# A two-block kernel on one core: the head-pair loop of its attention rolled up, one wait of GpSimd dropped, one VectorE step moved behind a copy

## The chip, the cores and the metric

One core of a Trainium2 chip runs the whole program. The metric is the device time of one execution in microseconds (us). The engines work side by side and meet through semaphores: TensorE (PE; its weight loads are shown apart as PEld), VectorE (DVE), ScalarE (ACT), GpSimd (POOL) and SyncE (SP), which issues the DMAs.

## The reference

Two transformer blocks over x of shape (4, 1024, 128), each an attention part and a feed-forward part, with modulated layer norms and gated residuals. The change lies in the attention of the second block and in that block's feed-forward, which is computed beside it:

```python
# second block, attention: 16 heads of 64, causal, 1024 rows per batch
q, k = einsum('qdh,bcd->bhcq', Q, x) * sq, einsum('qdh,bcd->bhcq', K, x) * sq
v    = einsum('vdh,bcd->bhcv', V, x) * sv
p    = softmax(where(causal, einsum('bhcq,bhCq->bhcC', q, k) / 64, -inf))
z    = einsum('dvh,bhcv->bcd', W, einsum('bhcC,bhCv->bhcv', p, v)) * (sqrt(2) / 16)
# second block, feed-forward: every operand is rounded to FP4 in blocks of 16
gate, up = fp4_linear(x, w_gate), fp4_linear(x, w_up)     # 128 -> 352
out      = fp4_linear(silu(gate) * up, w_down)            # 352 -> 128
```

## The kernel before, in words

The program goes through the first block's attention (a retention, up to about 250 us), routing and experts (to about 690 us), and then the second block's attention (about 690 to 1950 us), with a short end. Each engine has its own hand-written instruction order; there is no planner. In some stages of the first block an engine's batches or chunks run in a hardware loop (`Fori`), whose waits compare semaphores with registers; the second block's attention is written out: `batches` and `pairs_of_batch` are Python loops, so each of its 32 head pairs has instructions of its own on PE, ACT and DVE.

A batch has 8 pairs of heads (`AP = 8`), p = 0 to 7. Within a pair each engine runs its `pair(n, p, parity, prev, next_turn, tile)` over 8 steps (`TB = 8`), one per block of 128 query rows. In step i PE forms the scores of row block i for both heads (`scores_of`, L1377), turns the probabilities of block i-1 (`turn_probs`, L1417), and multiplies the values of block i-2 (`values_of`, L1393). DVE takes masked row maxima out of the scores (`masked_max`, L1792), ACT the exponentials (L990); DVE and ACT copy the turned probabilities (L539, L537). Step 7's tail runs in the next pair.

Woven into the steps are:

- the projections of the next pair (`project_next`, in steps 0, 1 and 2): PE computes six pieces m = 0 to 5 (q and k: L1342; v: L1345), ACT copies the even ones out, DVE the odd ones (`take_projection`, L559). In step 2 these are m = 4 and m = 5, the two halves of v. The last pair of a batch has none (`next_turn` is None).
- the feed-forward of one 128-row tile of the batch before (`tile = p - 1`; nothing in batch 0, nothing in pair 0). Step 1: PE the gate (`gate_tile`, L1485), ACT its tanh (L1040). Step 2: DVE multiplies both (`gate_tile` of DVE, L1859, in PSUM bank 7, `FFN_BANK`), then PE writes the up product into the same bank (`up_tile`, L1489), for which it waits for DVE's `h["gated"]`. Steps 3 to 7: DVE rounds the hidden row to FP4 (L1865, L465 to L482).
- the softmax's denominators of the pair before: PE turns their inverses in step 2 (L1361), ACT copies them in step 3, SP sends them out and back in broadcast form (L683, L687), and POOL multiplies the pair's values by them (`scale_values`, L806, four pieces of 128x256). Before each pair but the last two of a batch, POOL also waits for `a["max"]` of pair p + 2, that is, until DVE has begun that pair.

PE's order in step 2 is: scores, turn, values, turn, project m = 4 and m = 5, `up_tile`, `turn_inverses`. DVE's order in step 2 is: two masked maxima, the copy of a turned block, `gate_tile`, then the copy of m = 5.

Of the kernel before, what the change touches and what calls it, by code (L numbers as in the profile page):

```python
# [21 lines left out]
TB = T // P  # L22
# [18 lines left out]
AP = AH // 2  # L41
# [7 lines left out]
ONE = 1  # L49
# [22 lines left out]
def block_model_kernel(nc, io, out):  # L72
    ctx = ExitStack()
    with ctx:
# [3 lines left out]
        def sems(prefix, names):  # L78
            return {n: sem(prefix + n) for n in names.split()}
# [171 lines left out]
        def rcst(name):  # L251
# [25 lines left out]
        a = sems("a_", "xn xnT hT w0 w1 wz proj q_sb k_sb v_sb s max exp inv inv_T inv_sb bc_out bc scaled pT t0_sb t1_sb pv y z "  # L277
                       "delta x bn mv")
# [22 lines left out]
        def bank(n):  # L301
            return banks[:, n, :]

        def apart(eng):

            eng.sem_inc(kept_apart, 1)
# [193 lines left out]
        def measure_group(dve, sg, n, b, g):  # L500

            for k in range(GT):
                dve.bn_stats(tile_stats[:, GT * g + k, :], x[:, ds(TB * b + GT * g + k, 1), :]).then_inc(sg["bn"], 1)
            dve.wait_ge(sg["bn"], ONE + GT * n + GT)
            apart(dve)
            for k in range(GT):
                dve.bn_aggr(tile_meanvar[:, GT * g + k, :], tile_stats[:, GT * g + k, :]).then_inc(sg["mv"], 1)
            if g == NG - 1:
                keep_stats(dve, sg, b)
# [17 lines left out]
        def take_turned(eng, n, i, hh, prev):  # L527

            for q in range(1 + i // GT):
                w = min(GW, (i + 1) * P - q * GW)  # L530
                eng.wait_ge(a["pT"], turned(n, i, hh, q))
                if q == 0:

                    eng.wait_ge(a["pv"], ONE + TB * n + i - 1 + (i == 0 and not prev))
                to, frm = probsT[:, 2 * (i % 2) + hh, q * GW:q * GW + w], bank(turn_bank(i, hh, q))[:, 0:w]
                if hh == 0:
                    eng.activation(to, frm, ACT.Copy).then_inc(a["t0_sb"], 1)  # L537
                else:
                    eng.tensor_copy(to, frm).then_inc(a["t1_sb"], 1)  # L539
# [9 lines left out]
        def take_projection(eng, n, parity, m, frm):  # L549

            name, g = PROJECTIONS[m]
            eng.wait_ge(a["proj"], ONE + len(PROJECTIONS) * n + m + 1)
            to = {"q": q_pair[:, parity, g * GW:(g + 1) * GW], "k": k_pair[:, parity, g * GW:(g + 1) * GW],
                  "v": v_pair[:, parity, g * GT:(g + 1) * GT, :].rearrange("p t v -> p (t v)")}[name]
            if m in TAKEN_BY_SCALAR:

                eng.activation(to, bank(frm), ACT.Copy, scale=1.0 / (2 * AD) if name == "q" else 1.0).then_inc(a[name + "_sb"], 1)  # L557
            else:
                eng.tensor_copy(to, bank(frm)).then_inc(a[name + "_sb"], 1)  # L559
# [14 lines left out]
        def pairs_of_batch(eng, b, pair):  # L574

            pair(AP * b, 0, 0, False, 0, None)
            for p in range(1, AP):
                pair(AP * b + p, p, p % 2, True, (p + 1) // 2 if p + 1 < AP else None, p - 1)  # L580


        @block.sync
# [142 lines left out]
        def _(pool):  # L726
# [68 lines left out]
            def scale_values(b):  # L795

                for p in range(AP):
                    pool.wait_ge(a["bc"], ONE + 32 * (AP * b + p + 1))
                    if p < AP - 2:

                        pool.wait_ge(a["max"], ONE + 2 * TB * (AP * b + p + 2) + 1)
                    for part in range(4):
                        cols = slice(part * GW // 2, (part + 1) * GW // 2)
                        if part % 2 == 0:
                            pool.wait_ge(a["y"], ONE + 2 * (AP * b + p) + part // 2 + 1)
                        pool.tensor_tensor(yT[:, p, cols], yT[:, p, cols], scale_y[:, cols], ALU.mult).then_inc(a["scaled"], 1)  # L806
# [799 lines left out]
        def _(dve):  # L1606
# [174 lines left out]
            def attention_batch(b, first, next_b):  # L1781

                def masked_max(n, step, hh, prev):

                    u, w = 2 * step + hh, (step + 1) * P
                    dve.wait_ge(a["s"], ONE + 2 * TB * n + u + 1)
                    if step >= 2:
                        dve.wait_ge(a["pT"], turned(n, step - 2, hh, (step - 2) // GT))
                    elif prev:
                        dve.wait_ge(a["pT"], turned(n - 1, step + TB - 2, hh, 1))  # L1790
                    apart(dve)
                    dve.tensor_tensor_reduce(out=probs[:, 2 * (step % 2) + hh, 0:w],  # L1792
                                             in0=banks[:, 2 * hh:2 * hh + 2, :].rearrange("p n t -> p (n t)")[:, 0:w],
                                             in1=mask_row[:, T - w:T], scale=-1.0, scalar=BIG, op0=ALU.add, op1=ALU.min,
                                             accum_out=neg_max[:, u:u + 1]).then_inc(a["max"], 1)

                def invert(n, parity):

                    dve.wait_ge(a["exp"], ONE + 2 * TB * n + 2 * TB)
                    dve.wait_ge(a["inv_T"], ONE + n)  # L1800
                    dve.reciprocal(inv_den, denom[:, parity, :]).then_inc(a["inv"], 1)

                def pair(n, p, parity, prev, next_turn, tile):
                    for step in range(TB):
                        for hh in range(2):
                            masked_max(n, step, hh, prev)
                        if step:
                            take_turned(dve, n, step - 1, 1, prev)
                        elif prev:
                            take_turned(dve, n - 1, TB - 1, 1, True)  # L1810
                            invert(n - 1, 1 - parity)
                        if not first and not prev and step < NG:
                            apart(dve)
                            measure_group(dve, a, NG * (b - 1) + step, b - 1, step)
                        if tile is not None and not first and step == 2:
                            gate_tile(TB * (b - 1) + tile)
                        if next_turn is not None:
                            for m in AHEAD.get(step, ()):
                                if m not in TAKEN_BY_SCALAR:
                                    if m == 5 and prev:  # L1820
                                        dve.wait_ge(a["pv"], ONE + TB * n)
                                    take_projection(dve, n + 1, 1 - parity, m, AHEAD_BANKS[m % 2])
                        elif next_b is not None and step in (GT - 1, GT):
                            norm_group(dve, 2, a, next_b, step - GT + 1)
                        if tile is not None and not first:
                            m = TB * (b - 1) + tile
                            if step == 3:
                                dve.wait_ge(a["inv_sb"], ONE + n)
                                hidden_tile(m)
                            if step == 4:  # L1830
                                quantise_magic(dve, hidden_chain, t_hidden, FI)
                            if step == 5:
                                quantise_hidden_tile(m)
                        if not first:
                            if step == 6:
                                scale_rows_tile(TB * (b - 1) + p, p)
                            if step == 7:
                                quantise_rows_tile(TB * (b - 1) + p, p)
                        if tile is not None and not first and step == 7:
                            update_tile(m, tile)  # L1840
                    if next_turn is None:
                        take_turned(dve, n, TB - 1, 1, True)
                        invert(n, parity)
                        if next_b is not None:
                            first_pair(next_b)
# [11 lines left out]
                def gate_tile(m):  # L1857
                    dve.wait_ge(h["tanh"], ONE + m + 1)
                    dve.scalar_tensor_tensor(out=t_gated, in0=t_tanh, scalar=1.0, in1=bank(FFN_BANK)[:, 0:FI],  # L1859
                                             op0=ALU.add, op1=ALU.mult).then_inc(h["gated"], 1)  # L1860
# [72 lines left out]
                else:  # L1933
                    m = TB * b - 1
# [154 lines left out]
```

## Time and profile before

| | |
|---|---|
| median of 3 runs | 2020.54 us (2019.23 to 2026.31) |
| the profiled execution's own time | 2020.54 us |
| its span, first to last instruction | 2018.7 us (1.84 us lie around it) |
| PE busy | 1821.1 us, 90% of the span |
| DVE, ACT, POOL busy | 64%, 53%, 14% |
| granted TensorE clock, mean | 0.950 |

A pair of batches 1 to 3 takes 37.09 us. Times in rows are microseconds from the span's start, unless the row says ns. In a row of the timeline the bracket tells how long the engine had been idle before, and who ended that. L12 is line 12 of the kernel. "DVEq", "PEldq" are the sequencers of those engines, which run register and semaphore instructions.

### The profile page before, as it was taken

To read this page: it belongs to the slowest core of one execution; us is meant where nothing else is said; L and a number is where in the kernel's file an instruction comes from. 1 tells how busy PE (TensorE), PEld (TensorE's weight loads), DVE (VectorE), ACT (ScalarE), POOL (GpSimd) and SP (SyncE) were. 2 spreads that over 40 slices of the span, in tenths; PEclk is the share of its full clock that TensorE was granted. 3 is DMA by queue.
4 is the path that set the end of the run, shared out by engine and by line. 5 is a ranking of instruction groups with operands and counts; after the bars stand their busy time and mean duration, and the time that the engine had idled before them with its cause. 6 is when DMAs were issued, how large, how long until landed. Compare 5 with 4: busy or idle time off the path is not lost.

```text
span 2018.7 us, 38627 instructions
## 1 busy us (share of the span) xinstructions
PE 1821.1 (90%) x13137; PEld 1103.9 (55%) x13137; DVE 1286.7 (64%) x3168; ACT 1075.4 (53%) x2212; POOL 279.2 (14%) x341
## 2 busy tenths in 40 slices
PE   5888852599999899999999999899999999999976
PEld 3555531122222266666766667676666676667664
DVE  5677788333333356565667677567767757677768
ACT  2333321587887566566466566445656636566621
POOL 2444523100000000101120101120010120001110
PEclk8999956799999899999999999999999999999986
DMA  3000059978999001010100010101001010010100
GB/s 113 1 0 0 1 96 147 144 86 100 112 111 108 29 6 30 16 30 20 26 16 16 16 30 16 26 16 30 16 16 30 16 26 16 16 30 16 30 12 21
DMA packets 79177, 80.16 MB, mean 40 GB/s; under 512 B 5944, under 2 KB 59708, under 8 KB 78893
## 3 DMA queue, kind: packets, MB, share of 16 engines
q1 hardware_dynamic: 79021, 78.09, 24.1%
q8 instruction: 97, 1.59, 0.3%
q14 instruction: 59, 0.48, 0.1%
HBM read 70.06 MB, written 7.60 MB: 38 GB/s over the span
## 4 chain that ended last, share of the span: by engine, by line
PE 74%; issue 11%; DVE 7%; ACT 2%; DMA 2%; POOL 2%; SPq 1%; ACTq 0%; DVEq 0%; POOLq 0%; PEldq 0%
PE banks L1417 16%; PE banks L1377 16%; PE banks L1393 14%; PE banks L1342 6%; PE banks L1252 5%; PE banks L1261 5%; PE banks L1345 3%; PE banks L1530 3%; ACT arena L946 2%; DMA parts_dram<-arena 1%; PE banks L1284 1%; POOL arena L779 1%; PE banks L1500 1%; PE banks L1489 1%; PE banks L1485 1%
## 5 line engine op out<-in xcount | busy, mean ns | idle before, releaser
L1792 DVE CUSTOM_DVE_ANT_0 arena<-banks,mod_rows 128x640 f32<-128x640 f32 (+7 forms) x512 | 368.7, 755 | 137.1 <-PE banks L1377 120.7
L990 ACT ACTIVATE arena<-arena 128x640 f32<-128x640 f32 (+7 forms) x512 | 392.5, 770 | 64.2 <-DVE arena L1792 60.4
L1417 PE MATMUL banks<-const,arena 128*128 128x128 f32 x2304 | 362.9, 285 | 1.8 <-DVE arena L539 0.5
L1377 PE MATMUL banks<-arena 64*128 64x512 f32 (+3 forms) x1536 | 337.5, 517 | 5.3 <-DVE arena L1792 4.5
L1417 PEld LDWEIGHTS banks<-const,arena 128*128 128x128 f32 x2304 | 245.8, 141 | 157.7 <-issue 148.2
L537 ACT ACTIVATE arena<-banks 128x512 f32<-128x512 f32 (+3 forms) x384 | 174.5, 489 | 272.9 <-PE banks L1417 272.9
L1393 PE MATMUL banks<-arena 128*64 128x128 f32 x4608 | 308.1, 278 | 1.8 <-DVE arena L539 1.5
L946 ACT ACTIVATE arena<-banks 128x1024 f32<-128x1024 f32 x256 | 248.2, 1021 | 54.4 <-PE banks L1252 51.2
L1393 PEld LDWEIGHTS banks<-arena 128*64 128x64 f32 x4608 | 246.5, 136 | 43.5 <-issue 40.6
L539 DVE COPY arena<-banks 128x512 f32<-128x512 f32 (+3 forms) x384 | 201.8, 553 | 100.3 <-PE banks L1417 96.5
L806 POOL TENSOR_TENSOR arena<-arena,mod_rows 128x256 f32<-128x256 f32 x128 | 89.9, 735 | 1057.7 <-DVE arena L1792 567.4
L1748 DVE SCALAR_TENSOR_TENSOR arena<-banks,const,arena 128x512 f32 (+1 forms) x128 | 95.8, 750 | 202.6 <-PE banks L1261 200.3
L1377 PEld LDWEIGHTS banks<-arena 64*128 64x128 f32 x1536 | 152.0, 185 | 132.6 <-issue 98.0
L1252 PE MATMUL banks<-arena 99*128 (+1 forms) x512 | 145.9, 388 | 6.7 <-PEq L1242 2.1
L559 DVE COPY arena<-banks 128x512 f32<-128x512 f32 x96 | 66.3, 691 | 113.4 <-PE banks L1342 78.8
L1261 PE MATMUL banks<-arena 128*32 128x512 f32 x1024 | 137.2, 608 | 0.5 <-ACT arena L946 0.5
L1342 PE MATMUL banks<-arena 128*128 128x512 f32 x256 | 123.0, 606 | 3.3 <-issue 2.2
L1252 PEld LDWEIGHTS banks<-arena 99*128 99x128 bf16 x512 | 34.1, 98 | 152.3 <-ACT arena L946 80.2
L990 ACT ACTIVATION_READ_ACCUMULATOR arena<-arena 128x1 f32 x512 | 97.3, 190 | 0.0
L557 ACT ACTIVATE arena<-banks 128x512 f32<-128x512 f32 x96 | 57.1, 595 | 58.0 <-PE banks L1342 53.3
L1223 PE MATMUL banks<-const,arena 128*128 128x128 f32 x32 | 8.6, 434 | 66.8 <-POOL arena L447 66.8
L1342 PEld LDWEIGHTS banks<-arena 128*128 128x128 f32 x256 | 46.2, 199 | 38.7 <-issue 36.1
(199 smaller groups left out, 2006.2 us busy)
## 6 DMA issues: line engine op xcount, KB each, us to landing
arena<-wT_dram SPq DMA_DIRECT2D x128, 256.0 KB, 18.2
mod_rows<-inv_dram SPq DMA_DIRECT2D x64, 256.0 KB, 4.2
arena<-in_qkv SPq DMA_DIRECT2D x34, 192.0 KB, 4.2
arena<-parts_dram SPq DMA_DIRECT2D x48, 128.0 KB, 5.5
parts_dram<-arena SPq DMA_DIRECT2D x8, 384.0 KB, 8.5
x<-in_x SPq DMA_DIRECT2D x4, 512.0 KB, 9.0
wT_dram<-arena SPq DMA_DIRECT2D x8, 256.0 KB, 4.6
arena<-in_r_const SPq DMA_DIRECT2D x1, 1536.0 KB, 6.4
```

The source lines that it names most:

```text
L537: eng.activation(to, frm, ACT.Copy).then_inc(a["t0_sb"], 1)
L539: eng.tensor_copy(to, frm).then_inc(a["t1_sb"], 1)
L946: act.activation(hidden[:, u, :], banks[:, 2 * (u % 2):2 * (u % 2) + 2, :].rearrange("p n t -> p (n t)"), ACT.Gelu).then_inc(e["gelu"], 1)
L990: act.activation(row, row, ACT.Exp, bias=neg_max[:, u:u + 1], scale=-1.0, accum_out=denom[:, parity, u:u + 1]).then_inc(a["exp"], 1)
L1252: last = pe.matmul(bank(2 * (u % 2) + n), w1_stack[0:KST, pair * P:(pair + 1) * P], stack_flat[0:KST, ds(cj, 1), :].rearrange("k o t -> k ...
L1261: last = pe.matmul(bank(4 + half)[32 * n:32 * n + 32, :], w2_pairs[:, 4 * half + n, :], hidden[:, 2 * half + n // 2, n % 2 * GW:(n % 2 + 1 ...
L1342: last = pe.matmul(bank(to), w_qkv[:, parity, which, :], hT[:, g, :], start=True, stop=True)
L1377: last = pe.matmul(bank(2 * hh + at // GW)[:, 0:w], q_pair[head, parity, i * P:(i + 1) * P], k_pair[head, parity, at:at + w], start=True, ...
L1393: last = pe.matmul(bank(6)[hh * AD:(hh + 1) * AD, i % GT * P:(i % GT + 1) * P], v_pair[:, parity, kk, hh * AD:(hh + 1) * AD], probsT[:, 2 ...
L1417: last = pe.transpose(bank(turn_bank(i, hh, q))[:, kk % GT * P:(kk % GT + 1) * P], probs[:, 2 * (i % 2) + hh, kk * P:(kk + 1) * P], ident)
L1748: dve.scalar_tensor_tensor(out=slot, in0=bank(4 + half), scalar=cst("b2")[:, half:half + 1], in1=slot, op0=ALU.add, op1=ALU.mult).then_inc ...
L1792: dve.tensor_tensor_reduce(out=probs[:, 2 * (step % 2) + hh, 0:w], in0=banks[:, 2 * hh:2 * hh + 2, :].rearrange("p n t -> p (n t)")[:, 0:w ...
```

## The change

The six middle pairs of each batch become a hardware loop on PE, ACT and DVE: three iterations of two pairs, with the counter in a register, so that waits and some addresses depend on it. POOL no longer waits for pair p + 2 before it scales pair p. DVE's `gate_tile` in step 2 now comes behind the copy of m = 5 where there is one.

```diff
             pair(AP * b, 0, 0, False, 0, None)
-            for p in range(1, AP):
-                pair(AP * b + p, p, p % 2, True, (p + 1) // 2 if p + 1 < AP else None, p - 1)
+            with eng.Fori(0, AP // 2 - 1) as i:
+                pair(AP * b + 2 * i + 1, 2 * i + 1, 1, True, i + 1, 2 * i)
+                pair(AP * b + 2 * i + 2, 2 * i + 2, 0, True, i + 1, 2 * i + 1)
+            pair(AP * b + AP - 1, AP - 1, 1, True, None, AP - 2)
...
                 for p in range(AP):
                     pool.wait_ge(a["bc"], ONE + 32 * (AP * b + p + 1))
-                    if p < AP - 2:
-
-                        pool.wait_ge(a["max"], ONE + 2 * TB * (AP * b + p + 2) + 1)
...
-                        if tile is not None and not first and step == 2:
-                            gate_tile(TB * (b - 1) + tile)
                         if next_turn is not None:
                             for m in AHEAD.get(step, ()):
                                 if m not in TAKEN_BY_SCALAR:
...
                         if tile is not None and not first:
                             m = TB * (b - 1) + tile
+                            if step == 2:
+                                gate_tile(m)
```

## Rows read from the trace of the kernel before

**Rows 1.** A pair: us; busy of PE, PEld, DVE, ACT, POOL; granted clock; DMA share, GB/s

```profile
1049.68:1086.77 37.09, 37.09 (x305) 25.22 (x303) 26.94 (x70) 22.51 (x54) 2.78 (x4) 1.00 0.10 21
```

**Rows 2.** Timeline of DVE, steps 2 and 3 of batch 1's pair 3: start us, us

```profile
1121.46 0.51 DVE L1859 SCALAR_TENSOR_TENSOR arena<-arena,banks 128x352 f32<-128x352 f32 x1
1122.96 0.69 DVE L559 COPY arena<-banks 128x512 f32<-128x512 f32 x1 [0.99 <-PE banks L1345]
1124.82 0.69 DVE L1792 CUSTOM_DVE_ANT_0 arena<-banks,mod_rows 128x512 f32<-128x512 f32 x1 [1.17 <-PE banks L1377]
```

**Rows 3.** Timeline of PE in step 2 of the same pair

```profile
1122.68 0.76 PE L1489 MATMUL banks<-arena 128*128 128x352 f32 x2
1123.28 0.27 PE L1361 MATMUL banks<-const,arena 128*16 128x128 f32 x1
```

**Rows 4.** Timelines of DVE and PE, step 2 of batch 1's pair 7, which projects nothing

```profile
1266.14 0.42 DVE L539 COPY arena<-banks 128x256 f32<-128x256 f32 x1
1266.48 0.51 DVE L1859 SCALAR_TENSOR_TENSOR arena<-arena,banks 128x352 f32<-128x352 f32 x1
...
1267.04 0.86 PE L1489 MATMUL banks<-arena 128*128 128x352 f32 x2 [0.97 <-DVE arena L1859]
1267.74 0.27 PE L1361 MATMUL banks<-const,arena 128*16 128x128 f32 x1
```

**Rows 5.** Timeline of PE: the scores of step 5, in batch 0 and in batch 1

```profile
759.18 1.57 PE L1377 MATMUL banks<-arena 64*128 64x512 f32 x8
...
1092.34 2.23 PE L1377 MATMUL banks<-arena 64*128 64x512 f32 x8
```

**Rows 6.** Register instructions on PE's sequencer: ns min/median/max

```profile
L332 PEldq ALU_OP  x45: 32/32/36, 86.8 to 324.6; - x45
```

**Rows 7.** Timeline of PE: steps 0 and 7 of retention batch 2 (looped) and 3 (written out)

```profile
160.45 1.10 PE L1155 MATMUL banks<-arena 128*128 128x512 f32 x2 [1.48 <-ACT arena L885]
...
182.17 1.02 PE L1155 MATMUL banks<-arena 128*128 128x512 f32 x2
...
213.11 1.12 PE L1155 MATMUL banks<-arena 128*128 128x512 f32 x2 [1.20 <-DVE arena L1663]
...
234.60 1.02 PE L1155 MATMUL banks<-arena 128*128 128x512 f32 x2
```

**Rows 8.** DMA queues (packets, MB), 451.3:529.1 (experts' PE loop, first turn) and 529.3:606.8 (second)

```profile
q8 instruction: 3, 0.05, 0.4%
...
q1 hardware_dynamic: 4588, 8.35, 93.1%
```

**Rows 9.** The page: instruction loads; a broadcast and the shortest transfer, us to landing

```profile
q8 instruction: 97, 1.59, 0.3%
...
mod_rows<-inv_dram SPq DMA_DIRECT2D x64, 256.0 KB, 4.2
...
inv_dram<-arena SPq DMA_DIRECT2D x32, 8.0 KB, 1.4
```

**Rows 10.** Timelines: SP's broadcast in pair 3; the same in pair 7, and POOL behind it

```profile
1125.60 1.45 SPq L687 DMA_DIRECT2D mod_rows<-inv_dram  x2
...
1270.05 1.41 SPq L687 DMA_DIRECT2D mod_rows<-inv_dram  x2
...
1275.38 2.79 POOL L806 TENSOR_TENSOR arena<-arena,mod_rows 128x256 f32<-128x256 f32 x4 [13.20 <-DMA mod_rows<-inv_dram]
```

**Rows 11.** DVE beside POOL in pair 7; the same line in the whole span, ns min/median/max

```profile
1276.07 2.44 DVE L327 TENSOR_SCALAR arena<-x,meanvar,rstd 128x128 f32<-128x128 f32 x4
...
L327 DVE TENSOR_SCALAR arena<-x,meanvar,rstd x96: 311/341/1172, 34.5 to 1597.7; 128x128 f32<-128x128 f32 x48, 128x128 f32 x48
```

**Rows 12.** Timelines of DVE and PE in batch 1's pair 6, ahead of step 6

```profile
1242.39 0.34 DVE L474 TENSOR_SCALAR arena<-arena 128x352 uint32<-128x352 uint32 x1
...
1243.32 0.96 DVE L1792 CUSTOM_DVE_ANT_0 arena<-banks,mod_rows 128x768 f32<-128x768 f32 x1 [0.21 <-DVE arena L475]
...
1245.28 1.14 PE L1377 MATMUL banks<-arena 64*128 64x512 f32 x4
```

## The prediction

> **What bounds the kernel now.** I read the page first (its shares by engine), then the stages one pair at a time, then the timelines of PE and DVE inside one pair, and last the waits at each place that the diff touches. The stage of a pair [rows 1] is what matters: PE is busy for all of its 37.09 us at a granted clock of 1.00, DVE for 26.94, ACT for 22.51 and POOL for 2.78. So in the second block's attention PE sets the pace, and anything that makes PE stand still for a microsecond costs a microsecond, unless PE would have stood still later in the same pair anyway. That second clause has to be checked, because the ends of matmuls are modelled and can hide a wait. The scores of step 5 show one: the same eight matmuls take 1.57 us in batch 0, where DVE has no feed-forward tile, and 2.23 us in batch 1 [rows 5]. So 0.66 us of each 37.09 is PE waiting for DVE's maxima of step 4.
>
> **The change part by part.**
>
> *The move of `gate_tile`.* This is the part that I expect to decide. Now DVE multiplies the gate at 1121.46, while PE is still projecting m = 5; then it idles 0.99 us until PE has finished, and copies m = 5 at 1122.96 [rows 2]. PE goes from the projection to `up_tile` at 1122.68 with no gap, and to `turn_inverses` at 1123.28, 0.60 us later [rows 3]. `up_tile` overwrites the bank that the gate product is read from, so it waits for the product. After the change the product stands behind the copy, the copy stands behind PE's m = 5, and PE's next instruction after m = 5 is the `up_tile` that waits for the product. PE is in order: everything behind `up_tile` waits too.
>
> The price can be read from pair 7, which has no projections, so that there the product already comes after PE is through [rows 4]. A copy of 0.42 us starts at 1266.14 and the product at 1266.48, so one follows the other after its duration less 0.08. `up_tile` starts 0.56 us after the product's start (1267.04), after 0.97 us of PE idling, and `turn_inverses` 0.70 us after that. Put together for pair 3: copy at 1122.96; product at 1122.96 + 0.69 - 0.08 = 1123.57; `up_tile` at 1123.57 + 0.56 = 1124.13; `turn_inverses` at 1124.83 instead of 1123.28. That is 1.55 us a pair. It happens where there are both a tile and a projection: p = 1 to 6 of batches 1 to 3, 18 pairs. 18 x 1.55 = 27.9 us.
>
> Is it given back? The one hidden wait, 0.66 us at step 5, comes at the end of a DVE stretch that begins with the maxima of step 3, and those wait for PE's scores of step 3 (1.17 us of idling before them [rows 2]). The scores of step 3 stand behind `up_tile` on PE. So the bubble moves the start of that stretch with it, and the 0.66 stays. Lower bound, if all 0.66 were given back after all: 18 x 0.89 = 16.0 us. What DVE had to do behind the product (the maxima) is not late: it waits for PE.
>
> *The hardware loop, on the sequencers.* Each wait value of a pair becomes a register. Counted in the code, some 45 values a pair differ on PE; a register instruction takes 32 ns there [rows 6], so 1.4 us a pair if nothing covered it, 35 us over 24 pairs. The cover is PE's own array: 37.09 us of matmuls a pair [rows 1] run while the sequencer prepares the next ones, and 1.4 us more of preparing is little beside that. I take nothing for PE. For the chain from engine to engine the nearest case is the retention, run as a loop for batch 2 and written out for batch 3: from step 0 to step 7 it takes 182.17 - 160.45 = 21.72 us in the loop and 234.60 - 213.11 = 21.49 written out [rows 7], 0.23 more, some 0.03 a step. In a pair the only stretch where such hops lie on the path is DVE's from step 3 to step 5, so about 0.1 us in each of 18 pairs, 1.8 us. The ends: nothing, and 0.23 in all 24 looped pairs, 5.5 us.
>
> *The hardware loop, on code loading.* Written out, the code is read once: 97 loads of 16 KB on PE's queue [rows 9]. A body of two pairs is at most 97 x 2 / 32 = 6 such loads long. Is it loaded anew in each turn? The experts' loop on PE loads three blocks in its first turn and none in its second [rows 8]. So a loop of three blocks stays in. Whether six do no row shows; I take nothing, and for the bound one block missed at each taken branch, at the price of a small transfer (1.4 us) to a broadcast (4.2) [rows 9]. There are 2 taken branches a batch, 8 in all: 11 to 34 us.
>
> The Trainium skill speaks against the loop here: "Runtime: NRT & Kernel Launch", section "Instruction fetch mechanics", says that prefetch is purely sequential and that a taken branch to a target outside a window of two pages forces a fetch before execution goes on. The experts' loop, three blocks long and not loaded again, disagrees at that size; by the rule the sum here would get the 11 to 34 us of the paragraph above.
>
> *POOL's wait.* Now POOL scales pair p when pair p + 2 has begun. Without the wait it starts when the broadcast has landed: in pair 7, which has no such wait, 1275.38 - 1270.05 = 5.33 us after SP issues it [rows 10]. In pair 3 that would be 1125.60 + 5.33 = 1130.93, and 3 x 37.09 later, in pair 6, 1242.20. There DVE runs two short operations from SBUF to SBUF, from 1242.39 on [rows 12]. Such operations suffer beside POOL: in pair 7 four of L327 took 2.44 us, 0.61 each, where the median is 0.34 [rows 11]. Two of them late by 0.27 each make 0.54 us. Next late would be the maxima of step 5 (start 1243.32, 0.96 us, end 1244.28), which PE needs at 1245.28 [rows 12]: 1.0 us of cover. So I take nothing; if the cover were gone it would cost 0.54 x 18 = 9.7 us. Nothing can be won: the pairs concerned are scaled long before the batch's end, where PE reads them. SP's next broadcast waits for the scaling, which only comes earlier.
>
> *Sum.* 2020.54 (the profiled execution's own time, also the median) + 27.9 + 1.8 = 2050.2 us.
>
> **The rivals.**
>
> 1. *Not slower: the bubble sits in slack.* If the modelled ends hide more than the 0.66 us, so that the pace is set by a ring of DVE, ACT and PE, the bubble takes the place of later waits. To come out within 0.5% it would have to give back 1.0 of 1.55 us a pair after step 2 (10.1 us / 18 = 0.56 may remain). For it: the 0.66 in rows 5. Against it: that wait starts from PE's scores behind the bubble. Time with all given back: 2020.54 + 1.8 = 2022. With 0.66 given back: 2020.54 + 16.0 + 1.8 = 2038.
> 2. *The loop's body doesn't stay in.* For it: twice the blocks that any loop here has shown, and the page named above. Against it: rows 8. 2050.2 + 11 to 34 = 2061 to 2084. If PE's registers were uncovered, 2050.2 + 35 = 2085, which looks the same from outside.
> 3. *POOL's scaling makes DVE's late stretch later.* For it: rows 11. Against it: 1.0 us of cover. 2050.2 + 9.7 = 2060. The Trainium skill, "Advanced Engine Details and Errata", section "VectorE Performance Modes", says that VectorE's second SBUF port is shared with GpSimd, so that instructions in its two-port modes and GpSimd's block each other; the 0.61 against 0.34 agrees.
> 4. *Faster.* Fewer loads of code could free something only where PE waits for it, and in a pair it does not [rows 1]. I see no more than 2010 in it.
>
> **How the numbers follow.** The forecast's own case (27.9 whole, the rest small) gets 0.64 and lies within 2045 to 2056. The loop's body or its registers on PE's path 0.14; POOL 0.08; 0.66 given back 0.07; all given back 0.05; faster 0.02. The range of 2038 to 2072 leaves out all of the last two cases, half of the case of 0.66 and half of the dear loop, 0.17. What a measurement can tell from no change is 0.5%, some 10 us. Slower by more: 0.64 + 0.14 + 0.08 + 0.07 = 0.93; within: 0.05; faster: 0.02.
>
> **What would show it.** In the changed profile L1859 starts after L559 in step 2 of pairs 1 to 6, and PE idles about 1.3 us before L1489, ended by L1859, 18 times or some 23 us in all. A pair of batches 1 to 3 takes about 38.7 us instead of 37.09; a pair of batch 0, without a tile, stays as it is. PE's code loads fall by about 40 if the body stays in (16 of 32 pairs are no longer written out) and stay near 97 if not. POOL's L806 waits for the DMA, no longer for L1792. I am wrong if L1489 follows L1345 without a gap, if the step-5 wait shrinks by what step 2 gains, or if looped pairs of batch 0 grow by more than 0.3 us.

## The result and the profile after

The changed kernel takes 2076.37 us (median of 4 runs, 2073.9 to 2082.06) against 2021.68 (4 runs, 2019.23 to 2026.31): 1.0272 times, 95% interval 1.0244 to 1.0301, so 49 to 61 us slower. I had said 2050 us, within 2038 to 2072. The profiled execution took 2080.88 us, span 2079.1, 60.3 us more than before's.

A middle pair, from `turn_inverses` in step 2 of pair 4 to the same place in pair 5, in batch 2 (columns as in [rows 1]):

```profile
1512.89:1552.60 39.71, 38.45 (x304) 25.87 (x303) 27.74 (x70) 22.47 (x54) 3.27 (x4) 1.00 0.08 18
```

It takes 39.7 us instead of 37.09 [rows 1], at full clock. The 2.6 us more lie in three places. PE's timeline, first at the end of pair 5's step 2, then the scores of its step 6 (line numbers are one lower than before):

```profile
1551.90 0.86 PE L1488 MATMUL banks<-arena 128*128 128x352 f32 x2 [1.21 <-DVE arena L1858]
1552.60 0.27 PE L1360 MATMUL banks<-const,arena 128*16 128x128 f32 x1
...
1563.60 2.65 PE L1376 MATMUL banks<-arena 64*128 64x512 f32 x8
```

- `up_tile` idles 1.21 us for DVE's product, where there was no gap [rows 3]. Against before's pair everything behind it is 1.47 us later.
- The scores of steps 4 and 5 and the turned probabilities beside them lose 0.26 us together, 0.06 to 0.11 at a time.
- The scores of step 6 take 2.65 us where they took 1.78. This is some 0.86 us that I had at nothing.

DVE in pair 5, at the places of [rows 2] and [rows 12]:

```profile
1550.73 0.69 DVE L559 COPY arena<-banks 128x512 f32<-128x512 f32 x1 [1.27 <-PE banks L1344]
1551.34 0.51 DVE L1858 SCALAR_TENSOR_TENSOR arena<-arena,banks 128x352 f32<-128x352 f32 x1
...
1560.69 0.75 DVE L474 TENSOR_SCALAR arena<-arena 128x352 uint32<-128x352 uint32 x1
1561.47 0.75 DVE L475 TENSOR_SCALAR arena<-arena 128x352 f32<-128x352 f32 x1
1562.59 0.96 DVE L1791 CUSTOM_DVE_ANT_0 arena<-banks,mod_rows 128x768 f32<-128x768 f32 x1 [0.36 <-DVE arena L475]
...
1563.47 0.95 DVE L1791 CUSTOM_DVE_ANT_0 arena<-banks,mod_rows 128x768 f32<-128x768 f32 x1
```

POOL works beside them, released by the broadcast's landing as foreseen. Its row in the summary of waits (us in total, times, longest):

```profile
POOL arena L805 <- DMA mod_rows<-inv_dram: 1113.1, 32, 60.8
```

And in the timeline of this pair:

```profile
1560.19 3.31 POOL L805 TENSOR_TENSOR arena<-arena,mod_rows 128x256 f32<-128x256 f32 x4 [36.39 <-DMA mod_rows<-inv_dram]
```

Beside POOL, L474 and L475 take 0.75 us each instead of 0.34. The second head's maxima end at 1563.47 + 0.95 = 1564.42, 0.82 us after PE has come to the scores.

The rest lies outside the middle pairs. A turn of the loop is the place where an engine jumps from the end of the loop's body back to its start. At the turns in batch 1, DVE stands still between two of its instructions, with nothing to wait for but its own issue:

```profile
1116.09 0.29 DVE L1893 TENSOR_TENSOR x<-x,arena 128x128 f32 x1 [0.24 <-DVE arena L1889]
1119.54 0.29 DVE L1791 CUSTOM_DVE_ANT_0 arena<-banks,mod_rows 128x128 f32<-128x128 f32 x1 [3.16 <-issue]
```

Two instruction loads on DMA queue q14 begin there (from 1114.9 to 1118 us). And three stretches of these pairs ran at half clock (1.2 GHz): one behind that turn and one in pair 7 of each of batches 1 and 2. The windows of pair 7 in batch 1, of the stretch behind the turn, and of the slow one in pair 7:

```profile
1288.65:1323.43 34.78, 32.28 (x262) 22.78 (x260) 24.98 (x60) 16.85 (x36) 2.79 (x4) 0.90 0.10 22
1122.00:1126.00 4.00, 4.00 (x33) 3.10 (x29) 1.15 (x6) 1.69 (x5) 0.00 (x0) 0.57 0.00 0
1303.00:1310.00 7.00, 7.00 (x35) 4.36 (x33) 4.15 (x9) 4.25 (x9) 0.00 (x0) 0.51 0.00 0
```

PE's row in pair 7 of batch 2, the scores of step 6 after an idle time of 1.64 us:

```profile
1640.13 4.16 PE L1376 MATMUL banks<-arena 64*128 64x512 f32 x8 [1.64 <-DVE arena L1791]
```

Code on PE's queue is loaded less often, as foreseen ([rows 9] had 97):

```profile
q8 instruction: 59, 0.97, 0.2%
```

Where the 60.3 us of the profiled execution went:

| | us | from |
|---|---|---|
| bubble before `up_tile` | 26.5 | 18 x 1.47 |
| scores of step 6 | 14.3 | 15 pairs x 0.86, three pairs at some 0.45 (39.3 us) |
| late maxima and turns, steps 3 to 5 | 4.7 | 18 x 0.26 |
| four turns of the loop, batches 1 and 3 | 6.1 | 1.7 + 1.65 + 1.35 + 1.4, the first without the half clock behind it |
| half clock | 8.5 | 4.00 x (1 - 0.57) behind one turn; two pairs 7: 34.78 - 31.49 and 35.04 - 31.51 |
| batch 0 | 0.8 | 6 x 0.13 |
| sum | 60.9 | 60.3 measured |

### The profile page after: what moved, and what is told of

Its sections match the earlier page's. It is cut to its first block, busy times and chain, and to the rows that moved or that the text cites. A ratio compares the mean times of both kernels' runs of the same rounds, so it can differ in the third digit from the quotient of the medians.

```text
span 2079.1 us, 41510 instructions
## 1 busy us (share of the span) xinstructions
PE 1853.7 (89%) x13137; PEld 1121.3 (54%) x13137; DVE 1299.5 (63%) x3168; ACT 1072.8 (52%) x2212; POOL 285.2 (14%) x341
## 4 chain that ended last, share of the span: by engine, by line
PE 70%; issue 12%; DVE 9%; ACT 3%; DMA 2%; POOL 2%; SPq 1%; DVEq 0%; ACTq 0%; POOLq 0%; PEldq 0%
PE banks L1376 16%; PE banks L1416 15%; PE banks L1392 13%; PE banks L1341 5%; PE banks L1251 5%; PE banks L1260 5%; PE banks L1344 3%; PE banks L1529 3%; ACT arena L945 2%; DMA parts_dram<-arena 1%; PE banks L1283 1%; PE banks L1488 1%; POOL arena L781 1%; DVE arena L539 1%; PE banks L1484 1%
## 5 line engine op out<-in xcount | busy, mean ns | idle before, releaser
L1376 PE MATMUL banks<-arena 64*128 64x512 f32 (+3 forms) x1536 | 358.9, 520 | 8.6 <-DVE arena L1791 7.3
L805 POOL TENSOR_TENSOR arena<-arena,mod_rows 128x256 f32<-128x256 f32 x128 | 96.3, 783 | 1113.1 <-DMA mod_rows<-inv_dram 1113.1
L1376 PEld LDWEIGHTS banks<-arena 64*128 64x128 f32 x1536 | 164.6, 186 | 145.7 <-issue 101.7
```

The source lines that it names most:

```text
L1376: last = pe.matmul(bank(2 * hh + at // GW)[:, 0:w], q_pair[head, parity, i * P:(i + 1) * P], k_pair[head, parity, at:at + w], start=True, ...
```

## The experiments

**One edit at a time.** Each of the three edits alone on the kernel before, and the loop on some engines only.

`gate_alone`: `gate_tile` behind the copy of m = 5, nothing else.

```diff
-                        if tile is not None and not first and step == 2:
-                            gate_tile(TB * (b - 1) + tile)
...
+                            if step == 2:
+                                gate_tile(m)
```

> The kernel before with only DVE's gate_tile moved behind the copy of m = 5. Theory of the prediction's gate term: 18 bubbles of 1.47 to 1.55 us, +26 to +28 us, and every other step of a pair as before. Rival (the bubble is partly given back later in the pair by the late maxima of step 5): +16 us or less.

Measured 2052.69 us, ratio 1.0157 (1.0140 to 1.0174), so +28 to +35 us. The window of a pair:

```profile
1457.75:1496.39 38.64, 37.35 (x304) 25.27 (x303) 26.94 (x70) 22.50 (x54) 2.79 (x4) 1.00 0.09 20
```

PE's row just ahead of it:

```profile
1457.05 0.86 PE L1489 MATMUL banks<-arena 128*128 128x352 f32 x2 [1.28 <-DVE arena L1859]
```

38.64 is 37.09 + 1.55, the predicted sum to the hundredth. Nothing is given back. The whole is a little more than the 26 to 28 us that I expected: the profiled execution is 29.7 us longer than before's, and 27.9 of that are the 18 pairs.

`pool_alone`: POOL's wait for pair p + 2 removed, nothing else.

```diff
-                    if p < AP - 2:
-                        pool.wait_ge(a["max"], ONE + 2 * TB * (AP * b + p + 2) + 1)
```

> The kernel before with only POOL's wait for pair p + 2 removed. Theory after the result (the cover that counts is that of the second head's maxima, whose end before PE's scores of step 6 was 0.12 us, not 1.0): L474 and L475 at 0.75 us instead of 0.34 make the second maxima late by 0.7, PE's eight scores of step 6 take 2.4 to 2.65 us instead of 1.78 in 18 pairs, +11 to +16 us. Rival, as predicted (1.0 us of cover): 0 us, scores of step 6 stay at 1.78.

Measured 2034.21 us, ratio 1.0062 (1.0043 to 1.0081), so +9 to +16 us: the rival, no cost, fails. In the profile 14 of 18 pairs are longer, by 0.22 to 0.90 us, 8.8 us in all; one pair 7 at half clock adds 3.2. Whether a pair is hit, that is, whether POOL's work falls on L474 and L475, depends on when the broadcast lands. POOL, DVE and PE in a pair that was hit (POOL from 1096.15) and in one that wasn't (POOL from 1134.92):

```profile
1096.15 2.98 POOL L803 TENSOR_TENSOR arena<-arena,mod_rows 128x256 f32<-128x256 f32 x4 [34.91 <-DMA mod_rows<-inv_dram]
1134.92 2.81 POOL L803 TENSOR_TENSOR arena<-arena,mod_rows 128x256 f32<-128x256 f32 x4 [35.79 <-DMA mod_rows<-inv_dram]
...
1096.27 0.80 DVE L474 TENSOR_SCALAR arena<-arena 128x352 uint32<-128x352 uint32 x1
1097.10 0.75 DVE L475 TENSOR_SCALAR arena<-arena 128x352 f32<-128x352 f32 x1
...
1134.16 0.34 DVE L474 TENSOR_SCALAR arena<-arena 128x352 uint32<-128x352 uint32 x1
1134.54 0.34 DVE L475 TENSOR_SCALAR arena<-arena 128x352 f32<-128x352 f32 x1
...
1099.15 2.58 PE L1374 MATMUL banks<-arena 64*128 64x512 f32 x8
...
1137.05 1.78 PE L1374 MATMUL banks<-arena 64*128 64x512 f32 x8
```

DVE's two operations end at 1134.88 in the second pair, 0.04 us ahead of POOL. In the changed kernel the loop makes them start 0.2 us later, and every pair is hit, 15 of 18 in both operations.

`loop_alone` and `loop_dve`: the loop on all three engines, and on DVE with PE and ACT written out.

```diff
-            for p in range(1, AP):
+            with eng.Fori(0, AP // 2 - 1) as i:
...
+                pairs_of_batch(dve, b, pair, True)            # loop_dve; False for pe and act
```

> The kernel before with only the hardware loop, on PE, ACT and DVE. Theory after the result: register waits make DVE's chains in steps 3 to 5 later by 0.15 each, +0.2 to +0.3 us in each of 18 pairs (4 to 5.5 us), and DVE reads its code anew at some turns of the loop (1 to 3.5 us each, up to 8), together +6 to +16 us; code loads on PE's queue fall to about 60. As predicted: +1.8 us, nothing at the turns.

> The kernel before with the hardware loop on DVE alone, PE and ACT written out. If DVE's registers and code are what the loop costs, it costs as much as the loop on all three, +6 to +16 us, and DVE stands still at some turns of the loop with nothing to wait for. If PE's registers or its larger body are what it costs, +0 to +3 us here. PE's code loads stay near 97.

Measured 2037.63 us, ratio 1.0078 (1.0061 to 1.0095), and 2036.38 us, ratio 1.0072 (1.0055 to 1.0089): the same, and at the upper end of what I expected. In both profiles a pair takes 37.47 us, and turns in batches 1 and 3 cost 1.3 to 1.9 us, one with half clock behind it 3.3. DVE's order at a turn of `loop_dve` is that of the changed kernel:

```profile
1119.66 0.29 DVE L1798 CUSTOM_DVE_ANT_0 arena<-banks,mod_rows 128x128 f32<-128x128 f32 x1 [3.11 <-issue]
```

The 0.38 us a pair go with DVE's idle time ahead of maxima that follow its own chain; in `loop_alone`, where [rows 12] had 0.21:

```profile
1456.67 0.82 DVE L1794 CUSTOM_DVE_ANT_0 arena<-banks,mod_rows 128x640 f32<-128x640 f32 x1 [0.36 <-DVE arena L467]
...
1460.41 0.96 DVE L1794 CUSTOM_DVE_ANT_0 arena<-banks,mod_rows 128x768 f32<-128x768 f32 x1 [0.36 <-DVE arena L475]
```

Ahead of the second of these, from 1460.05 on, DVE's sequencer runs two register instructions that the kernel before doesn't have, one for each wait value of the maxima (ns min/median/max, in the window 1459 to 1461.5; the other one of L1788 comes behind):

```profile
L1788 DVEq ALU_OP  x2: 40/40/40, 1460.1 to 1460.5; - x2
L1790 DVEq ALU_OP  x1: 40/40/40, 1460.2 to 1460.2; - x1
```

`loop_pe_act`: the converse.

```diff
+                pairs_of_batch(dve, b, pair, False)           # True for pe and act
```

> The kernel before with the hardware loop on PE and ACT, DVE written out. If DVE carries the loop's cost (theory), 0 to +3 us, every pair of batches 1 to 3 at 37.1 us, no stall at the turns of the loop, and code loads on PE's queue near 60. If PE's registers or its large body add to it (rival), +5 us or more and pairs above 37.3 us.

Measured 2021.06 us, ratio 0.9997 (0.9986 to 1.0008); pairs at 37.09 us, no stall at a turn, 59 code loads on PE's queue. So PE's registers and its long body cost nothing that these runs can tell, as predicted, and the loop's price is DVE's.

**Where DVE's code lies.** Counted in the compiled code, the loop's body on DVE is 332 instructions of 64 bytes in batches 1 to 3 (229 in batch 0); PE's is some 1,330. The loads on q14 are of 8 KB (64 of them make 0.52 MB in the changed profile), 128 instructions each. By its place in that code the body touches four such pieces in batches 1 and 3, three in batches 0 and 2. `loop_head0` is `loop_alone` with the body's start put at the start of a piece:

```diff
+            at_head = {eng.engine: 0} if eng.engine == mybir.EngineType.DVE else None
+            with eng.bass.Fori(0, AP // 2 - 1, engines=[eng.engine], head_slot=at_head) as i:
```

> The hardware loop on all three engines, as in loop_alone, but DVE's loop body is put at the start of a block of code, so that its 332 instructions lie in three pieces of 128 in every batch; in loop_alone they lie in four pieces in batches 1 and 3 and in three in batches 0 and 2. Theory (a body of four pieces is read anew, one of three stays): no stall at the turns in any batch, some 6 us less than loop_alone, +9 to +12 us against before, the pairs themselves at 37.47 us as there. Rival (the stalls come from something else in batches 1 and 3, the position makes no difference): stalls of 1.4 to 1.9 us stay at four turns, +16 us.

At the turns the theory held; this one is in batch 1:

```profile
1113.99 0.29 DVE L1897 TENSOR_TENSOR x<-x,arena 128x128 f32 x1 [0.23 <-DVE arena L1893]
1114.78 0.29 DVE L1795 CUSTOM_DVE_ANT_0 arena<-banks,mod_rows 128x128 f32<-128x128 f32 x1 [0.49 <-issue]
```

A pair with a turn is 0.3 us or less longer than a middle pair, instead of 1.4 to 1.9. But entering the loop now costs 1.4 us in batches 2 and 3, and the time was 2035.86 us, ratio 1.0070 (1.0053 to 1.0086), which can't be told from `loop_alone`. What the position does is shown by the rows; a gain from it is not.

The loads themselves agree. From just ahead of the first turn to the end of the loop, q14 has 11 loads in batch 1 of the changed kernel (1114 to 1285 us) and 11 in batch 3; in batch 2 (1455 to 1625 us) it has none, and PE's queue one. The rows of batch 1 and of batch 2:

```profile
q14 instruction: 11, 0.09, 0.2%
...
q8 instruction: 1, 0.02, 0.0%
```

In `loop_head0` q14 has none in that stretch in any of these three batches.

**Both heads' maxima.** PE's eight scores of a late step are two heads' work, four matmuls each. `late_quant` leaves the kernel before as it is but for the rounding of the hidden row, which DVE does later, so that the maxima of steps 4 and 5 come earlier:

```diff
                             if step == 4:
-                                quantise_magic(dve, hidden_chain, t_hidden, FI)
+                                quantise_inverse(dve, hidden_chain, FI)            # L466, L467, from step 3
+                                quantise_scaled(dve, hidden_chain, t_hidden, FI)   # L472
                             if step == 5:
+                                quantise_exponent(dve, hidden_chain, FI)           # L474, L475
+                            if step == 6:
                                 quantise_hidden_tile(m)
...
+                            if tile is not None and not first and step == 7:       # PE, from step 6
+                                turn_hidden_tile(TB * (b - 1) + tile)
```

> The kernel before with the rounding of the hidden row spread over more steps of DVE (scale and inverse from step 3 to 4, exponent from 4 to 5, rounding from 5 to 6, PE's turn of it from step 6 to 7), so that the maxima of steps 4 and 5 are done earlier. Theory (PE's scores of two heads run side by side only when both heads' maxima are there): scores of step 5 take 1.57 us instead of 2.23, 0.66 less in 18 to 21 pairs, -10 to -14 us. Rival (the 0.66 comes back at a later step, where DVE then is late): 0 +- 4 us.

> late_quant and POOL's wait for pair p + 2 removed. Theory: with the exponent's two short operations gone from step 4, no short operation of DVE runs beside POOL there and the second head's maxima have cover, so that removing the wait costs at most 3 us more than late_quant (it costs 13 alone). Rival (POOL's scaling slows whatever DVE does then): again +13 us against late_quant.

`late_quant` took 2013.94 us, ratio 0.9955 (0.9939 to 0.9972): 6 to 12 us faster. A pair takes 36.60 us, and the scores of step 5 1.69 us, where 2.23 stood in [rows 5]:

```profile
1448.33 1.69 PE L1394 MATMUL banks<-arena 64*128 64x512 f32 x8
```

That is 0.54 us of the 0.66, near the low end of what I expected. `late_quant_pool` (the same, and POOL's lines gone as in `pool_alone`) took 2012.51 us, ratio 0.9953 (0.9936 to 0.9969), the same. POOL starts as early as in `pool_alone`, but meets another operation of DVE, L485 (L472 before). In 16 of 18 pairs L485 begins first and keeps its 0.53 us, POOL's four pieces take up to 3.2 us instead of 2.8, and the scores of step 6 stay at 1.78:

```profile
1444.99 3.10 POOL L820 TENSOR_TENSOR arena<-arena,mod_rows 128x256 f32<-128x256 f32 x4 [33.43 <-DMA mod_rows<-inv_dram]
...
1444.90 0.53 DVE L485 SCALAR_TENSOR_TENSOR arena<-arena 128x352 f32<-128x352 f32 x1
...
1447.69 1.78 PE L1391 MATMUL banks<-arena 64*128 64x512 f32 x8
```

In pairs 2 and 4 of batch 3 POOL begins 0.01 us ahead, L485 takes 1.10 us, and the pair 37.0 us instead of 36.60:

```profile
1725.29 3.08 POOL L820 TENSOR_TENSOR arena<-arena,mod_rows 128x256 f32<-128x256 f32 x4 [33.16 <-DMA mod_rows<-inv_dram]
1725.30 1.10 DVE L485 SCALAR_TENSOR_TENSOR arena<-arena 128x352 f32<-128x352 f32 x1
```

So other operations of DVE are slowed too when POOL begins first; with the two short ones moved away this happened in two pairs instead of 14. `loop_late_quant` puts the loop of `loop_alone` on `late_quant`:

> The hardware loop on all three engines over late_quant. Theory (the loop's 0.38 us a pair is DVE's chains coming late to PE's scores of steps 5 and 6, where before had no cover): with maxima done earlier the pairs grow by at most 0.15 us, and only the turns of batches 1 and 3 cost, some 6.5 us: +6 to +10 us against late_quant. Rival (registers cost their time whatever cover there is): 0.38 us in 18 pairs as well, +13 to +17 us against late_quant, as in loop_alone.

Here my theory missed. 2037.26 us, ratio 1.0067 (1.0054 to 1.0079), is some 23 us over `late_quant`, more than either theory gave. The turns cost 1.9 to 3.8 us, two of them with half clock beside them, 11.3 in all. And pairs take 37.2 us, 0.6 more than without the loop: the scores of step 5 grow from 1.69 to 1.87, and the rest lies at the change of pairs, where `late_quant` has DVE's rounding ahead of the maxima of step 7 and so no cover:

```profile
1472.02 1.23 DVE L1811 CUSTOM_DVE_ANT_0 arena<-banks,mod_rows 128x1024 f32<-128x1024 f32 x1 [0.36 <-DVE arena L475]
...
1475.15 1.06 PE L1436 MATMUL banks<-const,arena 128*128 128x128 f32 x8 [0.21 <-DVE arena L556]
```

My reading, which no further run tests, is that the 0.15 us more ahead of DVE's maxima is paid wherever DVE's chain ends last, and that `late_quant` had moved that place without giving DVE room.

**Who stands behind `up_tile`.** `gate_up_late` is `gate_alone` with PE's `up_tile` and `turn_inverses` in step 3, behind the first turned probabilities there; ACT's copy of the inverses moves accordingly:

```diff
                             turn_probs(n, step - 1, 0, prev)
+                            if tile is not None and not first and step == 3:
+                                up_tile(TB * (b - 1) + tile)
+                            if prev and step == 3:
+                                turn_inverses(n - 1, FFN_BANK)
```

> gate_alone with PE's up_tile and turn_inverses moved from the end of step 2 to step 3, behind the scores and the first turn there (ACT's copy of the inverses moves behind its copy of a turned block accordingly). Theory (the 1.55 us are PE standing in order behind up_tile, which waits for the product): by then the product is there, the bubble is gone, pairs at 37.1 to 37.3 us, 0 to +4 us against before instead of +28 to +32. Rival (the product behind the copy makes DVE's own chain late): pairs stay above 38 us.

Measured 2020.05 us, ratio 0.9980 (0.9969 to 0.9992). The bubble is gone with DVE's order as in the change; PE's scores, turned probabilities and `up_tile`:

```profile
1441.50 1.13 PE L1377 MATMUL banks<-arena 64*128 64x512 f32 x4
1442.56 0.55 PE L1417 MATMUL banks<-const,arena 128*128 128x128 f32 x3
1442.95 0.77 PE L1489 MATMUL banks<-arena 128*128 128x352 f32 x2
```

Pairs take 37.10 us. So the price was PE's queue behind the waiting matmul. The rows put the small gain in pair 7: its idle time in [rows 4] goes too (32.24 us instead of 33.21 from pair 6 to pair 7).

**POOL and the clock in pair 7.** `pool_later` is the kernel before with one wait more, `late_quant_pool_later` has it with `late_quant`, `after_pool_later` with the changed kernel:

```diff
+                    if p == AP - 2:
+                        pool.wait_ge(a["max"], ONE + 2 * TB * (AP * b + p + 1) + 2 * 5 + 1)
```

> The kernel before with one wait more: POOL scales pair 6 of a batch only after the first maxima of step 5 of pair 7. Theory (two-operand work of POOL slows DVE's four L327 there from 1.1 to 2.4 us, which makes PE idle 1.36 us ahead of the scores of step 6): L327 back at about 1.1 us, that idle time under 0.3 us and those scores shorter, 1 to 2 us in batches 1 and 2, 2 to 4 us in all. Rival (the idle time stems from pair 7's lack of other work, not from POOL): no change.

> late_quant and the later scaling of pair 6. If both hold, they add: 2 to 4 us less than late_quant, -11 to -13 us against before.

> The changed kernel with one wait more: POOL scales pair 6 of a batch only after the first maxima of step 5 of pair 7. Theory (the half clock in pair 7 follows PE's idle time of 1.46 and 1.64 us there): idle under 0.3 us, no half clock in pair 7 of batches 1 and 2, the two pairs 3.4 to 4.5 us shorter than in the changed kernel's profile, 2 to 9 us in all. Rival (the clock falls by the length of the work before it, whatever idles): half clock in the same two places, 2 us or less.

`pool_later`: 2019.91 us, ratio 0.9983 (0.9974 to 0.9991). L327 is back at 1.11 us, where it took 2.44 [rows 11], and PE no longer idles ahead of step 6:

```profile
1276.25 1.11 DVE L327 TENSOR_SCALAR arena<-x,meanvar,rstd 128x128 f32<-128x128 f32 x4
...
1279.79 2.64 PE L1379 MATMUL banks<-arena 64*128 64x512 f32 x8
```

By the rows that is 0.6 us in each of two batches, less than expected; the timed runs say 2 to 5 us, and what makes the difference stays open. `late_quant_pool_later` took 2011.75 us, ratio 0.9936 (0.9923 to 0.9950), 10 to 16 us under the kernel before. This is the lowest median here; that the two gains add fits, but its interval overlaps with that of `late_quant` alone.

In `after_pool_later` the profile did what the theory said, pair 7 at full clock in all batches:

```profile
1290.69:1321.58 30.89, 29.82 (x262) 21.40 (x260) 24.41 (x60) 16.95 (x36) 3.06 (x4) 1.00 0.11 25
```

It takes 30.9 us instead of 34.8. But the time was 2077.99 us, ratio 1.0274 (1.0260 to 1.0288), no less than the changed kernel's; the 2 to 9 us that I expected don't show. The changed kernel's profiled execution, the one with the half clock, took 2080.88, 4.5 over its median. How much of the half clock belongs to the median these runs don't show: the two intervals leave room for some 6 us. Across the profiles such idle times of PE were followed by the half clock once at 1.40 us (`pool_alone`) and not at 1.85 (`loop_dve`); what decides it stays open.

`after_head0` is the changed kernel with DVE's body placed as in `loop_head0`.

> The changed kernel with DVE's loop body at the start of a block of code. Theory: the four turns of batches 1 and 3 cost 0.3 us or less instead of 1.35 to 1.7 (and no half clock behind them), entering the loop costs up to 1.4 us in one to three batches; 2 to 7 us less than the changed kernel. Rival: no change at the turns.

Measured 2073.84 us, ratio 1.0256 (1.0242 to 1.0270), 2.5 us less than the changed kernel, which the intervals can't separate. In its profile there is no half clock behind a turn, and entering the loop costs 1.2 us more in batches 2 and 3. A pair with a turn is up to 0.95 us longer than a middle pair, where I had expected 0.3. In the longest, of batch 2, 0.56 us of this is not the turn's: POOL began 0.03 us ahead of L472, which took 1.08 us instead of 0.52:

```profile
1434.97 1.08 DVE L472 SCALAR_TENSOR_TENSOR arena<-arena 128x352 f32<-128x352 f32 x1
```

## Why the prediction was wrong

The direction was right, and the size was 26 us short, outside the range. Step by step:

- *The bubble, 27.9 us: right.* It is 1.55 us a pair alone, 1.47 in the changed kernel (26.5). That it isn't given back was right as well: the scores of step 5 stayed slow (2.23 us became 2.30).
- *POOL's wait, "1.0 us of cover", taken as nothing: wrong, and the largest miss.* I measured the cover from the end of the first head's maxima. PE's eight scores need the second head's too, and those end 0.12 us before PE comes to them. The two rows of pair 3 in the kernel before that I should have set side by side are DVE's second maxima and PE's scores:

```profile
1132.94 0.95 DVE L1792 CUSTOM_DVE_ANT_0 arena<-banks,mod_rows 128x768 f32<-128x768 f32 x1
...
1134.01 1.78 PE L1377 MATMUL banks<-arena 64*128 64x512 f32 x8
```

  So nothing was taken for what cost 14.3 us. The bound was short as well, 0.54 us for what is 0.86: L474 and L475 lose 0.41 each, not 0.27. Rival 3 names what happened, at 9.7 us. The Trainium skill, "TensorEngine Tiling (Array Packing)", section "Tiling Modes", says that tiles of the array work independently and in parallel. The rows agree, as matmuls of 64 rows go here: with both heads ready eight take 1.78 us, with the second head late 2.65.
- *Code loading: right for PE, and not asked for DVE.* I looked at PE's queue alone and weighed the rule on taken branches there. PE's body stayed in. DVE's did not where it touches four pieces: 6.1 us at four turns. The Trainium skill, "Runtime: NRT & Kernel Launch", section "Instruction fetch mechanics", which I had cited for the taken branch, also states that the instruction store is 32 KiB on most engines and 128 KiB on PE. That PE's body of some 1,330 instructions stays and DVE's of 332 doesn't always agrees with it in kind; I had used the rule without this difference. By size alone DVE's 21 KB (332 x 64 bytes) would fit as well: that three pieces stay and four don't is what the runs show.
- *Registers: 35 us on PE excluded rightly, the hops mis-sized.* I had 0.1 us a pair; it was 0.26 (0.38 in the loop alone): 4.7 us instead of 1.8. DVE waits 0.15 us more at several places of one pair, and I had counted them as one hop of the retention.
- *PE idling 1.2 us ahead of `up_tile`, batch 0 under 0.3 us more, POOL waiting for the DMA, 38 fewer loads on PE's queue: right.* The 38.7 us a pair were 39.7, for the reasons above.

Together: 27.9 + 1.8 predicted; 26.5 + 14.3 + 4.7 + 6.1 + 0.8 = 52.4 found by the rows without the half clock, against 54.7 between the medians. Alone, the three edits cost 31.7, 13.2 and 16.6 us between medians, 61.5 together, each known to some 3 or 4 us; so they about add, and what they share is not resolved.

## What to carry to other kernels

Cover is measured at the last of the inputs that a group of instructions needs, and where two matmuls of half the array's rows run side by side, the later of the two sets the group. An edit is priced at every engine that it touches: a loop that PE doesn't feel can stall another engine whose code doesn't stay in. Edits that each make the same chain a little later share one margin, so that a margin of 0.1 us, as here, is to be counted as none.

## Not expected

- Whether a loop's body on DVE is read anew at its turn went with its place in the code: its 332 instructions were not loaded again where they touch three pieces of 128, and cost 1.3 to 1.9 us a turn where they touch four.
- A wait that seemed to have no use, POOL's for pair p + 2, kept POOL's work out of two DVE operations that it would slow from 0.34 to 0.75 us; with those two moved, the time without the wait was the same.
- Which of DVE and POOL begins first decides who waits: 0.02 us behind L485, POOL's four pieces took 3.16 us instead of 2.8 and L485 its 0.53; 0.01 us ahead of it, L485 took 1.10.
